# Node-weight products: order of the parts, and the odd chunks of the last two quarters

### Which function is being tuned?

```python
N, IN, OUT, K, D = 1024, 64, 64, 3, 16
w = einsum('nd,dkio->nkio', embedding, weight)
As = [eye(N), A, 2.0 * (A @ A) - eye(N)]
x_g = einsum('knm,bmc->bnkc', stack(As), x)
out = einsum('bnki,nkio->bno', x_g, w) + einsum('nd,do->no', embedding, bias)
x = layernorm(x + out)
```

### What was edited?

The parts now go by columns: all four pairs of columns 0 to 511 first, then those of columns 512 to 1023, the last one in two quarters as before. Only part 0 is begun before order 2 is ready, and the parts take their banks in turn from a ring of four (`part_bank`). The odd chunks of the two quarters are copied by ScalarE and multiplied by GpSimd like all the others, and VectorE only sums them.

```diff
--- before.py
+++ after.py
@@ -74,10 +74,11 @@
         turned_orders = [sb(f"cheb{i}T", [P, N // 2]) for i in range(K)]
         cheb1 = sb("cheb1", [P, NC, F])
         OH = O // CH
-        parts = [(j, col * 512, (col + 1) * 512) for j in range(G) for col in range(CH)]
+        parts = [(j, col * 512, (col + 1) * 512) for col in range(CH) for j in range(G)]
         parts[-1:] = [(G - 1, 512, 768), (G - 1, 768, 1024)]
         LAST_PART = len(parts) - 1
-        part_bank = lambda n, t: y[0][t][:, 0:256] if n == LAST_PART else y[parts[n][0] % 2][t][:, parts[n][1]:parts[n][2]]
+        part_bank = lambda n, t: y[n // 2 % 2][t][:, n % 2 * 512:n % 2 * 512 + parts[n][2] - parts[n][1]]
+        own_rows = lambda n: slice(0, (parts[n][2] - parts[n][1]) // D)
         part_rows = lambda n: slice(parts[n][1] // D, parts[n][2] // D)
         weighted = [sb(f"weighted{i}", [P, OH, D]) for i in range(2)]
         copied, weighted_odd = [sb(f"copied{i}", [P, OH, D]) for i in range(2)], [sb(f"weighted_odd{i}", [P, OH, D]) for i in range(2)]
@@ -147,11 +148,11 @@
                 nc.gpsimd.affine_select(out=bias_blocks[:, :, :], in_=bias_blocks[:, :, :], compare_op=ALU.is_ge, fill=0.0,
                                         base=D - 1, pattern=[[D, NC], [0, O]], channel_multiplier=-1).then_inc(bias_spread, 1)
                 pool.wait_ge(first_odd_summed, NF)
-                for n in range(LAST_PART - 1):
+                for n in range(LAST_PART + 1):
                     pool.wait_ge(y_copied, n + 1)
                     if n >= 2:
                         pool.wait_ge(odd_summed, n - 1)
-                    nc.gpsimd.tensor_tensor(weighted_odd[n % 2][:, :, :], copied[n % 2][:, :, :], emb_sb[:, 2 * parts[n][0] + 1, :].unsqueeze(1).broadcast_to([P, OH, D]), ALU.mult).then_inc(odd_weighted, 1)
+                    nc.gpsimd.tensor_tensor(weighted_odd[n % 2][:, own_rows(n), :], copied[n % 2][:, own_rows(n), :], emb_sb[:, 2 * parts[n][0] + 1, :].unsqueeze(1).broadcast_to([P, own_rows(n).stop, D]), ALU.mult).then_inc(odd_weighted, 1)
 
             @block.tensor
             def _(pe):
@@ -210,16 +211,13 @@
                 diffuse(nc, k, cheb1, prod[1], range(NC)).then_inc(prod_ready, 1)
                 pe.wait_ge(w_loaded, 32)
                 pe.wait_ge(bias_added, 2)
-                for n in range(CH):
-                    times_weights(n, range(first_order(n), 2))
+                times_weights(0, (1,))
                 pe.wait_ge(cheb2T_ready, 1)
-                for n in range(CH):
-                    times_weights(n, (2,)).then_inc(y_ready, 1)
-                for n in range(CH, LAST_PART + 1):
-                    free = n - 2 * CH if n < LAST_PART else 2 * CH
-                    if free >= 0:
-                        pe.wait_ge(y_read, free + 1)
-                        pe.wait_ge(y_copied, free + 1)
+                times_weights(0, (2,)).then_inc(y_ready, 1)
+                for n in range(1, LAST_PART + 1):
+                    if n >= 4:
+                        pe.wait_ge(y_read, n - 3)
+                        pe.wait_ge(y_copied, n - 3)
                     times_weights(n, range(first_order(n), K)).then_inc(y_ready, 1)
                 for n in range(LAST_PART - 1, LAST_PART + 2):
                     pe.wait_ge(summed_ready, n)
@@ -238,13 +236,13 @@
                 nc.scalar.activation(turned_orders[1][:, :], prod[0], ACT.Copy).then_inc(cheb1T_ready, 1)
                 act.wait_ge(cheb1_turned, 1)
                 nc.scalar.activation(rows(cheb1[:, 0:G, :]), k.pair[:, 0:Q], ACT.Copy).then_inc(cheb1_act, 1)
-                for n in range(LAST_PART - 1):
+                for n in range(LAST_PART + 1):
                     act.wait_ge(y_ready, n + 1)
                     if n >= 2:
                         act.wait_ge(odd_weighted, n - 1)
                     else:
                         act.wait_ge(first_odd_weighted, NF)
-                    nc.scalar.activation(copied[n % 2][:, :, :], part_bank(n, 1).rearrange("p (o d) -> p o d", d=D), ACT.Copy).then_inc(y_copied, 1)
+                    nc.scalar.activation(copied[n % 2][:, own_rows(n), :], part_bank(n, 1).rearrange("p (o d) -> p o d", d=D), ACT.Copy).then_inc(y_copied, 1)
 
             @block.vector
             def _(dve):
@@ -285,37 +283,26 @@
                 dve.wait_ge(prod_ready, 2)
                 nc.vector.scalar_tensor_tensor(out=turned_orders[2][:, :], in0=prod[1], scalar=2.0, in1=turned_orders[0][:, :], op0=ALU.mult, op1=ALU.subtract).then_inc(cheb2T_ready, 1)
 
-                def embedded(n, t):
-                    return emb_sb[:, 2 * parts[n][0] + t, :].unsqueeze(1).broadcast_to([P, (parts[n][2] - parts[n][1]) // D, D])
-
-                def weigh_and_sum(n, t, count, into):
-                    own = part_rows(n)
-                    product = into[:, 0:own.stop - own.start, :]
+                def weigh_and_sum(n):
+                    product = weighted[n % 2][:, own_rows(n), :]
                     dve.wait_ge(y_ready, n + 1)
-                    nc.vector.tensor_tensor(product, part_bank(n, t).rearrange("p (o d) -> p o d", d=D), embedded(n, t), ALU.mult).then_inc(y_read, 1)
-                    dve.wait_ge(y_read, count)
-                    nc.vector.reduce_sum(summed[:, 2 * parts[n][0] + t, own], product, axis=AX_X).then_inc(summed_ready, 1)
+                    if n >= 2:
+                        dve.wait_ge(summed_ready, n - 1)
+                    nc.vector.tensor_tensor(product, part_bank(n, 0).rearrange("p (o d) -> p o d", d=D), emb_sb[:, 2 * parts[n][0], :].unsqueeze(1).broadcast_to([P, own_rows(n).stop, D]), ALU.mult).then_inc(y_read, 1)
+                    dve.wait_ge(y_read, n + 1)
+                    nc.vector.reduce_sum(summed[:, 2 * parts[n][0], part_rows(n)], product, axis=AX_X).then_inc(summed_ready, 1)
 
                 def sum_odd(n):
                     dve.wait_ge(odd_weighted, n + 1)
-                    nc.vector.reduce_sum(summed[:, 2 * parts[n][0] + 1, part_rows(n)], weighted_odd[n % 2][:, :, :], axis=AX_X).then_inc(odd_summed, 1)
-
-                for n in range(LAST_PART - 1):
-                    if n >= 2:
-                        dve.wait_ge(summed_ready, n - 1)
-                    weigh_and_sum(n, 0, n + 1, weighted[n % 2])
+                    nc.vector.reduce_sum(summed[:, 2 * parts[n][0] + 1, part_rows(n)], weighted_odd[n % 2][:, own_rows(n), :], axis=AX_X).then_inc(odd_summed, 1)
+
+                for n in range(LAST_PART + 1):
+                    weigh_and_sum(n)
                     if n >= 1:
                         sum_odd(n - 1)
-                weigh_and_sum(LAST_PART - 1, 0, LAST_PART, weighted[1])
-                sum_odd(LAST_PART - 2)
-                dve.wait_ge(summed_ready, LAST_PART - 1)
-                weigh_and_sum(LAST_PART - 1, 1, LAST_PART + 1, weighted[0])
-                dve.wait_ge(summed_ready, LAST_PART)
-                weigh_and_sum(LAST_PART, 0, LAST_PART + 2, weighted[1])
+                sum_odd(LAST_PART)
                 dve.wait_ge(summed_ready, LAST_PART + 1)
-                weigh_and_sum(LAST_PART, 1, LAST_PART + 3, weighted[0])
-                dve.wait_ge(summed_ready, LAST_PART + 3)
-                dve.wait_ge(odd_summed, LAST_PART - 1)
+                dve.wait_ge(odd_summed, LAST_PART + 1)
                 dve.wait_ge(bias_added, 2)
                 nc.vector.tensor_tensor(rows(xn), rows(x_biased[:, :, :]), rows(summed[:, :, :]), ALU.add).then_inc(done, 1)
 
```

### Where does the old version spend its time?

How to read it: one execution, slowest core, us unless ns; L and a number is a source line. 1 busy time by engine, 2 the same in 40 slices (tenths; PEclk the granted TensorE clock), 3 DMA queues, 4 the chain that set the end, 5 groups by cost and what they waited for, 6 DMA issues and landing times. The chain is left out here.

```text
span 443.2 us, 7997 instructions; the slowest of 8 cores (442.0 to 443.2 us)
## 1 busy us (share of the span) xinstructions
PE 388.0 (88%) x3124; PEld 194.3 (44%) x3124; DVE 374.2 (84%) x549; ACT 282.1 (64%) x445; POOL 110.3 (25%) x87
## 2 busy tenths in 40 slices
PE   5999899968998999999999999985887888898773
PEld 2234645623453545454544545643563422243223
DVE  3328976599999999999999999559766999999984
ACT  2102210458778878888788788526735697999943
POOL 2605200300000101010010101000000478999950
PEclk9999999989999999999999999998999999999987
DMA  7985800320000000000000000000005000000001
GB/s 207 327 154 137 305 9 1 104 86 1 2 2 1 1 1 2 2 0 1 1 1 2 2 1 0 3 0 2 0 3 189 1 1 0 1 1 0 0 1 24
DMA packets 12340, 17.55 MB, mean 40 GB/s; under 512 B 7056, under 2 KB 8592, under 8 KB 12176
## 3 DMA queue, kind: packets, MB, share of 16 engines
q1 hardware_dynamic: 12304, 17.05, 13.0%
HBM read 16.78 MB, written 0.26 MB: 38 GB/s over the span
## 5 line engine op out<-in xcount | busy, mean ns | idle before, releaser
L811 ACT ACTIVATE l_probs<-l_probs,l_neg_max 128x1024 f32<-128x1024 f32 x72 | 83.0, 1153 | 22.0 <-DVE l_neg_max L916 22.0
L904 DVE TENSOR_TENSOR l_scaled_scores<-wide,adj_rows 128x1024 f32<-128x1024 f32 x72 | 87.6, 1217 | 4.9 <-PE wide L584 4.4
L821 ACT ACTIVATE l_probs_t<-pair 128x512 f32<-128x512 f32 x140 | 75.6, 593 | 22.5 <-PE pair L598 22.4
L916 DVE CUSTOM_DVE_ANT_0 l_probs<-l_scaled_scores,l_probs 128x1024 f32<-128x1024 f32 x72 | 87.3, 1213 | 0.1
L584 PE MATMUL wide<-l_keys,l_xt 64*128 64x512 f32 x256 | 70.0, 623 | 0.3 <-DVE l_scaled_scores L904 0.3
L598 PEld LDWEIGHTS pair<-ident,l_probs 64*128 64x128 f32 x1136 | 42.4, 141 | 58.4 <-issue 49.2
L598 PE MATMUL pair<-ident,l_probs 64*128 64x64 f32 x1136 | 51.6, 231 | 17.7 <-ACT l_probs_t L821 11.9
L614 PE MATMUL spare<-l_probs_t,xn 128*64 128x256 f32 x480 | 58.6, 386 | 0.0
L911 DVE TENSOR_SCALAR l_probs<-l_scaled_scores 128x1024 f32<-128x1024 f32 x72 | 49.0, 681 | 0.1
L614 PEld LDWEIGHTS spare<-l_probs_t,xn 128*64 128x64 f32 x480 | 31.7, 136 | 30.2 <-issue 8.3
L1484 DVE SCALAR_TENSOR_TENSOR adj_rows<-wide,l_agg_f,l_beta 128x1024 f32<-128x1024 f32 x32 | 40.8, 1277 | 1.4 <-ACT l_c_and_cbeta L1379 0.7
(11 more groups left out here) (350 smaller groups left out, 559.1 us busy)
## 6 DMA issues: line engine op xcount, KB each, us to landing
adjT<-in_adjT SPq DMA_DIRECT2D x8, 512.0 KB, 10.8
adj_rows<-in_adj SPq DMA_DIRECT2D x8, 512.0 KB, 10.7
adjT_early<-in_adjT SPq DMA_DIRECT2D x1, 2048.0 KB, 10.1
l_adjT_late<-in_adjT SPq DMA_DIRECT2D x1, 2048.0 KB, 9.9
l_w_raw<-in_weight SPq DMA_DIRECT2D x1, 1024.0 KB, 15.9
l_w_raw<-in_weight SPq DMA_DIRECT2D x2, 256.0 KB, 8.8
l_whT<-in_WhT SPq DMA_DIRECT2D x2, 256.0 KB, 16.5
l_wh<-in_Wh SPq DMA_DIRECT2D x2, 256.0 KB, 9.8
```

The lines of the kernel that those rows point to most:

```text
L811: nc.scalar.activation(a.probs[q % RING][:, :], a.probs[q % RING][:, :], ACT.Exp, bias=a.neg_max[:, col:col + 1], scale=-1.0, accum_out=a. ...
L821: nc.scalar.activation(a.probs_t[n % 2][:, :, turned_columns(c, t)], half_of(k.pair, t).rearrange("p (m n) -> p m n", n=F), ACT.Copy).then ...
L904: nc.vector.tensor_tensor(by_parity(a.scaled_scores[q % 2][:, :]), by_parity(k.wide[q % 2][:, :]), adj_by_parity(q % NC), ALU.mult).then_i ...
L916: nc.vector.tensor_tensor_reduce(out=a.probs[q % RING][:, :], in0=a.scaled_scores[q % 2][:, :], in1=a.probs[q % RING][:, :], scale=-1.0, s ...
```

### What were the times without the change?

| what | before |
|---|---|
| median of 3 executions | 446.19 us (445.22 to 446.79) |
| the profiled execution | 444.94 us |
| its span on the slowest core | 443.2 us |
| TensorE matmul busy | 388.0 us (88%) |
| VectorE busy | 374.2 us (84%) |
| ScalarE busy | 282.1 us (64%) |
| GpSimd busy | 110.3 us (25%) |
| granted TensorE clock, mean per core | 0.982 to 0.985 |

### What did the forecast say?

TensorE and VectorE were both taken as nearly full, with VectorE ending the stretch; 0.25 us left from the head and two multiplications off the tail move its last addition from 52.17 to 51.05, giving 445.1 us (443.9 to 446.3).

### Did it help?

| what | before | after |
|---|---|---|
| median of 10 executions | 446.39 us (445.15 to 447.39) | 444.84 us (444.47 to 445.73) |
| the profiled execution | 444.94 us | 445.06 us |
| its span on the slowest core | 443.2 us (core 1) | 443.2 us (core 2) |
| from TensorE's first product of the stretch to VectorE's last addition, all 8 cores | 20.94 to 20.95 us | 19.82 to 19.83 us |

The account below looks back on a forecast made before the run.

Parts of the forecast that it names:

- The main cause: Tail of VectorE's queue: two quarter multiplications, about 0.45 us each with the hand-over, go to ScalarE and GpSimd.
- From the first quarter to the last addition: End of VectorE's stretch: first quarter taken at about 48.07 us, last addition starting at 51.05 instead of 52.17.
- The early start: Head of the stretch: first part alone brings its products at about 33.2 us instead of 35.0; only 0.25 us is left.
- some 1.8 us won at the head: First part's products, ready at about 33.2 us instead of 35.0 with that part begun alone.
- the 0.25 us ahead of the first quarter: VectorE takes the last full part at 46.15 instead of 46.40 us, the first quarter at about 48.07 instead of 48.31.
- the way to a slower result: End of stretch: GpSimd's two quarters come a microsecond or more late, VectorE waits; about 446.6 us; chance of slower 0.08.
- 0.25 us to spare: GpSimd's last quarter, an estimated 0.7 us, starts at about 49.6, ends near 50.35, ahead of its sum at 50.6.
- The price taken for a quarter multiplication: VectorE's tail: about 0.45 us with the hand-over for each of the two multiplications taken off.

### Why was the prediction right, and which step of it missed?

- **The time.** Predicted: 445.1 us, 1.1 us less than before. Measured: 444.84 us, a ratio of 0.997 (0.9956 to 0.9983), which is 1.3 us. The stretch itself, from TensorE's first product to VectorE's last addition, went from 20.95 to 19.82 us on all eight cores, 1.13 us.

- **The main cause.** Two multiplications of 128x256, those of the odd chunks of the last part's two quarters (256 columns each), went from VectorE to GpSimd, with a copy by ScalarE ahead of each. They had stood at the very end of VectorE's queue, where TensorE was about to end and only VectorE stood between the products and the layer norm. From the first quarter to the last addition it took 3.86 us before and 2.99 after, as predicted (2.98). With this part of the change alone, in the old order, the kernel took 444.71 us (ratio 0.9964, 0.995 to 0.9978), and the stretch was 0.94 us shorter; 0.88 of it lay behind the first quarter, and the rest comes from the order of two waits (below). That run's larger gain in the total (1.6 us) comes in part from fewer cores at a granted clock of 0.974 to 0.976; among executions without such a core it was 0.98 us.

- **The early start is worth almost nothing.** The prediction said that of some 1.8 us won at the head only 0.25 would be left, because VectorE needs 1.91 us for a part and TensorE 2.6 us for each of the last parts. The estimate of 1.8 was 0.1 too much: VectorE did start 1.71 us earlier, and then waited 0.57 us for TensorE ahead of each of the last two full parts. With the order alone, odd quarters left on VectorE, the kernel took 446.44 us (ratio 0.9996, 0.9982 to 1.001), and the stretch was 0.19 us shorter. With two parts begun together in the new order, as before the change, VectorE started 0.85 us later than with the whole change and its last addition came at the same time, 19.82 us after TensorE's first product. Time won ahead of a wait for a slower engine is used up in that wait. The Trainium skill's page "Perfetto Trace Analysis", section "Optimization Strategy", says that a kernel can have regimes with different most-contended engines, and to look for the gaps within each. The trace agrees: in the parts of two orders VectorE is the slower engine (1.91 us a part against 1.7), in those of three it is TensorE (2.6 us). The share of VectorE over the kernel, 84% both before and after, tells nothing of this; the two gaps of 0.57 us do.

- **The step that missed** is where the 0.25 us ahead of the first quarter come from. They were put down to the new order alone. It gives 0.19. Another 0.07 come from the order of two waits in VectorE's new loop, which the prediction did not look at: where two waits stand ahead of an instruction and the late one comes last, VectorE starts 0.07 us after ScalarE on the same products; with the late one first, both start within 0.01 us. Swapping only these waits in the kernel before made the stretch 0.07 us shorter, 20.88 instead of 20.95. That the two together make 0.26, next to the 0.25 predicted, is luck. Why an early wait ahead of the late one costs this time is not shown. The Trainium skill's page "Perfetto Trace Analysis", section "Identifying Dependency Chains", says that an instruction that waits for several engines may have semaphore instructions with the further waits put in ahead of it. The trace doesn't list those instructions, so no run here shows whether one of them takes the 0.07 us; with one wait alone, at VectorE's first part before the change, it started together with ScalarE (34.97 and 34.97).

- **GpSimd in time, but only just.** The prediction named as the way to a slower result that GpSimd hands over its quarters late. It did not: it took 0.72 to 0.73 us for a quarter (0.7 was estimated). But where the prediction left it 0.25 us to spare, it had 0.10: with one more quarter multiplication on GpSimd, whose result nobody reads and which delays its last product by 0.68 us, VectorE waited for it and the stretch grew by 0.58 us. This is the second term that the prediction had off.

- **Half a chunk is not half the cost.** The price taken for a quarter multiplication, 0.41 to 0.45 us against 0.69 for twice the columns, came from the trace. The Trainium skill's page "VectorE: DVE Perf Modes", section "The TRN2 errata", gives (N+151)/0.96 ns for a fp32 `tensor_tensor` add of N elements. An estimate by it is 424 ns for 256 elements and 691 for 512. The trace agrees for these multiplications, which read PSUM: 0.41 to 0.42 and 0.68 to 0.69 us.

### What carries over to other kernels?

Follow the queue of the engine that ends a stage back to the last wait it had for a slower engine. Work taken off behind that wait counts in full (0.88 us here), work moved forward ahead of it counts only up to that wait (0.19 of 1.71 us). When work is handed to a helper engine at the very end, work out when the helper's buffer comes free too: here that left 0.10 us, and a piece 0.68 us longer took 0.58 us of the gain back.

### What did the runs show of the hardware that was not expected?

- Where two waits stand ahead of one VectorE instruction, it starts 0.07 us late when the one that is released last stands second (VectorE at 46.32 and ScalarE at 46.25 on the same products), and at most 0.01 when it stands first (45.82 and 45.81). With one wait alone there is no delay either (34.97 and 34.97).
- GpSimd took 1.27 us for a multiplication of 128x512 and 0.72 to 0.73 for 128x256, more than half the time for half the columns; two of these without a wait between them start 0.68 us apart.
- The same program up to TensorE's first product of this stretch (30 to 33 us after the start) reaches it up to 1.95 us apart on the eight cores of one execution (30.67 to 32.62), while the stretch behind it, which waits for no load, repeats to 0.02 us. Changes of this size are read from the stretch, not from the total.
- A small drop of one core's granted clock weighs more than this change. Over 26 executions of the kernel before, eight cores each, the 21 readings with a mean granted clock of 0.973 to 0.976 had a mean span of 445.1 us, the 178 at 0.981 and above 443.2. The time is that of the slowest core, so one such core is enough.
